# Routed experts on blocks of expert-sorted rows in place of all experts for all tokens

### Which function is being tuned?

```python
scores = sigmoid(x @ router_weight.T)            # 16 experts in 4 groups
s = scores + e_bias                              # 2 groups by the sum of their best two,
topk = top_k(where(group_mask, s, 0.0), 2)       # then 2 experts
w = take(scores, topk); w = w / (w.sum() + 1e-20)
combine = zeros(T, 16).at[rows, topk].add(w)
h1 = einsum('th,ehi->tei', x, w_up)              # 256 -> 128
a = relu2(h1) * combine[:, :, None]              # relu2(x) = relu(x)**2
routed = einsum('tei,eih->th', a, w_down)        # 128 -> 256
shared = relu2(x @ shared_up) @ shared_down      # 256 -> 512 -> 256
out = x_residual + routed + shared
```

### What was edited?

Each token's normalised row is written twice, by indirect DMA, to a DRAM buffer `sorted_rows`, at positions that put the rows of one expert together, each expert starting on a multiple of 128. There are at most 2 x 16 + 16 - 1 = 47 blocks of 128 rows; all 47 are computed, in 12 groups of four. A block's expert is read into a PE register, which addresses its weights in SBUF. Block results go to `routed_rows` in DRAM, come back by 32 indirect DMAs (two rows for each token), are scaled by the token's weights and added. Before that, the four batches compute only the shared experts; the routing is done once for all 2048 tokens. `attend` also stores zeros to `sorted_rows` at 20 of its steps. Normalised rows are kept in the place of `attn`. Cut to its core:

```diff
+def rows_of(D, K, b):
+    return entries(K.attn, b * D.G, D.G).rearrange("p g w -> p (g w)").rearrange("p (t e) -> p t e", e=D.E)
...
+                    sp.dma_start(S.sorted[bass.ds(i * 3 * P, 3 * P), :].rearrange("(p r) e -> p r e", p=P),
+                                 K.zeros_b[:, :].bitcast(F32).unsqueeze(1).to_broadcast([P, 3, D.E])).then_inc(K.zeroed, 16)
...
+            def load_sorted(g):
+                n = group_blocks(g)
+                if g >= 3:
+                    sp.wait_ge(M.turned_in, g - 2)
+                sp.dma_start(M.rows[:, g % 3, 0:n], S.sorted[4 * g * P:(4 * g + n) * P, :].rearrange(
+                    "(s p) e -> p s e", p=P)).then_inc(sorted_loaded[g % 3], 16)
+            def store_routed(g):
+                n = group_blocks(g)
+                sp.wait_ge(M.copied_a, g + 1)
+                sp.wait_ge(M.copied_d, g + 1)
+                sp.dma_start(S.routed[4 * g * P:(4 * g + n) * P, :].rearrange("(s p) e -> p s e", p=P),
+                             M.y[g % 2][:, 0:n]).then_inc(y_stored[g % 2], 16)
...
+            pool.wait_ge(K.zeroed, 16 * 20)
+            pool.wait_ge(M.placed_ready, 1)
+            for b in range(B):
+                pool.wait_ge(K.rows_normed, TB * (b + 1))
+                for t in range(TB):
+                    for k in range(2):
+                        at = b * TB + t
+                        pool.indirect_dma_start(
+                            out=S.sorted, out_offset=bass.IndirectOffsetOnAxis(ap=M.pos[:, k, at:at + 1], axis=0),
+                            in_=rows_of(D, K, b)[:, t], in_offset=None).then_inc(M.scattered, 16)
+            for g in range(NG):
+                pool.wait_ge(M.rectified, g + 1)
+                if g >= 2:
+                    pool.wait_ge(M.turned_mid, g - 1)
+                n = group_blocks(g) * P
+                pool.tensor_tensor(M.act[:, g % 2, 0:n], M.relu[:, g % 2, 0:n], M.relu[:, g % 2, 0:n], ALU.mult
+                                   ).then_inc(M.squared, 1)
+            pool.wait_ge(y_stored[0], 16 * ((NG + 1) // 2))
+            pool.wait_ge(y_stored[1], 16 * (NG // 2))
+            pool.wait_ge(M.hidden_done, NG)
+            for b in range(B):
+                for t in range(TB):
+                    for k in range(2):
+                        at = b * TB + t
+                        pool.indirect_dma_start(
+                            out=gathered_rows[:, 2 * at + k, :], out_offset=None, in_=S.routed,
+                            in_offset=bass.IndirectOffsetOnAxis(ap=M.pos[:, k, at:at + 1], axis=0)
+                        ).then_inc(gathered[b], 16)
...
+            for g in range(NG):
+                group_relu(g)
+                if g + 1 < NG:
+                    group_high(g + 1)
+                if g >= 1:
+                    copy_a(g - 1)
+                act_high(g)
+            copy_a(NG - 1)
...
+            def shared_add(b):
+                dve.wait_ge(M.down_done, b + 1)
+                for pair in range(2):
+                    rows = entries(K.x_sb, b * TB + 2 * pair, 2).rearrange("p t e -> p (t e)")
+                    dve.tensor_tensor(rows, rows, M.ps_o[pair][:, :], ALU.add).then_inc(M.shared_added, 1)
...
+            for b in range(B):
+                last = b == B - 1
+                if not last:
+                    mean_square(dve, D, K, M, b + 1)
+                    head_scale(dve, D, K, M, b + 1)
+                    norm_heads(dve, D, K, M, b + 1)
+                low(b, 0)
+                if not last:
+                    heads_low(dve, D, K, M, b + 1)
+                for n in range(1, NS):
+                    low(b, n)
+                if not last:
+                    add_rows(dve, D, K, M, b + 1)
+                    row_stats(dve, D, K, M, b + 1)
+                    norm_rows(dve, D, K, M, b + 1)
+                shared_add(b)
+                if not last:
+                    rows_low(dve, D, K, M, b + 1)
...
+            dve.wait_ge(M.scored, 1)
+            link(dve.tensor_tensor(M.biased[:, :, :], M.score[:, :, :],
+                                   K.bias[:, :].unsqueeze(1).to_broadcast([P, NT, NE]), ALU.add))
...
+            for k in range(2):
+                link(dve.tensor_reduce(M.top_val[:, :], M.biased[:, :, :], AX.X, ALU.max))
+                link(dve.tensor_tensor(M.key[:, :, :], M.biased[:, :, :], over(M.top_val[:, :], NE), ALU.is_equal))
+                link(dve.tensor_tensor(M.key[:, :, :], M.key[:, :, :],
+                                       M.order[:, :].unsqueeze(1).to_broadcast([P, NT, NE]), ALU.mult))
+                link(dve.tensor_reduce(M.top_val[:, :], M.key[:, :, :], AX.X, ALU.max))
+                link(dve.tensor_tensor(M.hot[:, k], M.key[:, :, :], over(M.top_val[:, :], NE), ALU.is_equal))
+                if k == 0:
+                    link(dve.scalar_tensor_tensor(flat(M.biased[:, :, :]), flat(M.hot[:, k]), FAR,
+                                                  flat(M.biased[:, :, :]), ALU.mult, ALU.add))
+            dve.tensor_tensor(M.chosen[:, :, :], M.hot[:, 0], M.hot[:, 1], ALU.add).then_inc(M.chosen_ready, 1)
+            dve.wait_ge(M.counted_done, 1)
+            ranks = M.ps_x[1][:, 0:(NT + 1) * NE].rearrange("p (t e) -> p t e", e=NE)
+            link(dve.tensor_tensor(M.counted[:, :, :], ranks[:, NT].unsqueeze(2).to_broadcast([P, NE, NT]),
+                                   M.full[:, :].unsqueeze(1).to_broadcast([P, NE, NT]), ALU.is_gt))
+            link(dve.tensor_reduce(M.blocks[:, :], M.counted[:, :, :], AX.X, ALU.add))
+            link(dve.tensor_tensor(M.upto[:, :, :], M.blocks[:, :].unsqueeze(1).to_broadcast([P, NE, NE]),
+                                   M.before[:, :, :], ALU.mult))
+            link(dve.tensor_reduce(M.base[:, :], M.upto[:, :, :], AX.X, ALU.add))
+            link(dve.tensor_tensor(M.place[:, :, :], ranks[:, 0:NT],
+                                   M.base[:, :].unsqueeze(1).to_broadcast([P, NT, NE]), ALU.add))
+            link(dve.tensor_tensor(M.placed[:, :, :, :], M.hot[:, :, :, :],
+                                   M.place[:, :, :].unsqueeze(1).to_broadcast([P, 2, NT, NE]), ALU.mult))
+            link(dve.tensor_reduce(M.pos_sum[:, :, :].rearrange("p k t -> p (k t)"),
+                                   M.placed[:, :, :, :].rearrange("p k t e -> p (k t) e"), AX.X, ALU.add))
+            dve.tensor_copy(M.pos[:, :, :], M.pos_sum[:, :, :]).then_inc(M.placed_ready, 1)
...
+            for b in range(B):
+                dve.wait_ge(gathered[b], 16 * 2 * TB)
+                for k in range(2):
+                    if k == 1:
+                        dve.wait_ge(M.combined, 2 * TB * b + TB)
+                    for t in range(TB):
+                        at = b * TB + t
+                        row = entry(K.x_sb, at)
+                        dve.scalar_tensor_tensor(row, gathered_rows[:, 2 * at + k, :], M.share[:, k, at:at + 1],
+                                                 row, ALU.mult, ALU.add).then_inc(M.combined, 1)
...
+            def down(b):
+                pe.wait_ge(M.low_done, NS * b + NS)
+                if b:
+                    pe.wait_ge(M.shared_added, 2 * b)
+                for t in range(TB):
+                    for n in range(NS):
+                        ins = matmul3(pe, M.ps_o[t // 2][:, (t % 2) * E:(t % 2 + 1) * E],
+                                      [M.act_hl[:, low, n, t * P:(t + 1) * P] for low in range(2)],
+                                      [w[:, n, E:2 * E] for w in (K.ffn_h, K.ffn_l)],
+                                      start=n == 0, stop=n == NS - 1)
                 ins.then_inc(M.down_done, 1)
...
+            for b in range(B):
+                last = b == B - 1
+                up(b, 0)
+                if b == 0:
+                    pe.wait_ge(M.rw_low, 1)
+                    logits(0)
+                up(b, 1)
+                if not last:
+                    turn_heads(pe, D, K, M, b + 1)
+                up(b, 2)
+                up(b, 3)
+                if not last:
+                    pe.wait_ge(M.logits_copied, b + 1)
+                    project_heads(pe, D, K, M, b + 1)
+                down(b)
+                if not last:
+                    turn_rows(pe, D, K, M, b + 1)
+                    logits(b + 1)
...
+            def turn_in(g):
+                pe.wait_ge(sorted_loaded[g % 3], 16 * (g // 3 + 1))
+                if g >= 1:
+                    pe.wait_ge(M.xg_low, KC * g)
+                for c in range(KC):
+                    for n in range(group_blocks(g)):
+                        ins = pe.transpose(M.ps_t[c][:, n * P:(n + 1) * P], M.rows[:, g % 3, n, c * P:(c + 1) * P],
+                                           K.ident[:, :])
+                ins.then_inc(M.turned_in, 1)
+            def owners(g):
+                return [bass.ds(pe.value_load(M.owner[0:1, 4 * g + n:4 * g + n + 1], min_val=NS, max_val=D.NX - 1), 1)
+                        for n in range(group_blocks(g))]
```

(246 more changed lines are left out.)

484 lines of the change are left out of this document (154 added, 330 removed).

### What did one profiled run look like?

One profiled execution on the slowest core, in us unless ns is written; L12 is line 12 of the kernel. 1 busy time (PEld: TensorE's weight loads), 2 busy tenths in 40 slices (PEclk: granted clock), 3 DMA queues, 4 the chain that ended last, 5 costly groups with the idle time before them and its releaser, 6 DMA issues. The chain is left out here.

```text
span 758.6 us, 13727 instructions
## 1 busy us (share of the span) xinstructions
PE 679.7 (90%) x4059; PEld 473.5 (62%) x4091; DVE 515.0 (68%) x989; ACT 352.0 (46%) x511; POOL 279.9 (37%) x373
## 2 busy tenths in 40 slices
PE   2988998999999999999999866889898879897996
PEld 1874654665666566666665544666676667676774
DVE  5845664777777777777777435678577768666765
ACT  2441453665666566555556632334433434343342
POOL 9100133444444444333334353234233333242442
PEclk9995798999999999999999998899999999999999
DMA  5463384222212221211111101521231114211530
GB/s 167 161 216 111 99 314 139 59 67 74 74 54 72 74 71 54 60 47 43 38 50 59 57 1 35 93 69 29 57 98 55 43 33 107 69 41 27 127 97 29
DMA packets 50117, 60.14 MB, mean 79 GB/s; under 512 B 6224, under 2 KB 29280, under 8 KB 50080
## 3 DMA queue, kind: packets, MB, share of 16 engines
q1 hardware_dynamic: 48416, 58.64, 27.0%
q10 hardware_dynamic: 1664, 1.07, 0.5%
HBM read 42.12 MB, written 17.04 MB: 78 GB/s over the span
## 5 line engine op out<-in xcount | busy, mean ns | idle before, releaser
L844 DVE TENSOR_REDUCE attend_neg_max<-attend_ps_m 128x1 f32<-128x512 f32 (+3 forms) x352 | 220.5, 640 | 105.5 <-PE attend_ps_m L946 96.6
L780 ACT ACTIVATE attend_probs<-ps_s 128x1024 f32<-128x1024 f32 x160 | 161.4, 1022 | 135.1 <-PE ps_s L930 135.1
L719 POOL TENSOR_SCALAR_AFFINE_SELECT attend_probs<-attend_probs 128x512 f32<-128x512 f32 x128 | 80.0, 637 | 256.8 <-ACT attend_probs L780 256.8
L942 PE MATMUL attend_ps_m<-k_ring,q_ring 96*128 96x256 f32 (+3 forms) x512 | 168.1, 385 | 6.8 <-DVEq L835 5.4
L1178 POOL TENSOR_TENSOR experts_act<-experts_relu,experts_weight 128x512 f32<-128x512 f32 x64 | 85.6, 1338 | 149.4 <-ACT experts_relu L1244 125.8
L1118 DVE TENSOR_TENSOR k_ring<-experts_act,k_ring 128x512 fp32r<-128x512 f32 x76 | 85.5, 1125 | 71.3 <-ACT k_ring L1250 68.4
L942 PEld LDWEIGHTS attend_ps_m<-k_ring,q_ring 96*128 96x128 f32 x512 | 88.1, 197 | 72.9 <-issue 42.9
L930 PE MATMUL ps_s<-q_ring,k_ring 128*128 128x384 f32 (+3 forms) x512 | 123.0, 353 | 5.7 <-issue 5.3
L1244 ACT ACTIVATE experts_relu<-experts_ps_h 128x512 f32<-128x512 f32 x80 | 47.8, 598 | 140.9 <-PE experts_ps_h L89 140.9
L968 PE MATMUL attend_ps_pv<-attend_probs,v_ring 128*17 128x512 f32 (+3 forms) x1024 | 93.9, 440 | 1.7 <-POOL attend_probs L719 1.6
L930 PEld LDWEIGHTS ps_s<-q_ring,k_ring 128*128 128x128 f32 x512 | 79.5, 197 | 10.5 <-issue 7.5
(11 more groups left out here) (173 smaller groups left out, 854.1 us busy)
## 6 DMA issues: line engine op xcount, KB each, us to landing
experts_weight<-comb_rows SPq DMA_DIRECT2D x64, 256.0 KB, 3.3
k_ring<-k_halves SPq DMA_DIRECT2D x32, 192.0 KB
q_ring<-q_halves SPq DMA_DIRECT2D x128, 48.0 KB
q_halves<-ffn_h SPq DMA_DIRECT2D x8, 512.0 KB, 4.2
k_halves<-ffn_h SPq DMA_DIRECT2D x8, 512.0 KB, 4.6
values<-v_stage SPq DMA_DIRECT2D x4, 544.0 KB, 6.0
v_ring<-values SPq DMA_DIRECT2D x32, 68.0 KB, 1.8
q_halves<-ffn_l SPq DMA_DIRECT2D x8, 256.0 KB, 3.4
```

The source lines that it names most:

```text
L719: pool.affine_select(out=view, in_=view, pattern=[[0, SH], [1, P]], compare_op=ALU.is_ge, fill=0.0, base=0, channel_multiplier=-1).then_in ...
L780: act.activation(M.probs[:, u], M.ps_s[:, parity], ACT.Exp).then_inc(M.exp_done, 1)
L844: dve.tensor_reduce(M.neg_max[:, tile, heads[0]:heads[-1] + 1], M.ps_m[(NF * j + f) % 2][:, 0:len(heads) * (tile + 1) * P] .rearrange("p ( ...
L942: pe.matmul(ps[:, n * n_k:(n + 1) * n_k], K.q_ring[0:3 * ROWS, j, s, tile * P:(tile + 1) * P], K.k_ring[0:3 * ROWS, j, 0:n_k], start=n == ...
```

### How long did it take before?

| | |
|---|---|
| measured | 759.21 us |
| profiled execution's span | 758.6 us |
| PE busy | 679.7 us (90%) |
| DVE busy | 515.0 us (68%) |
| ACT busy | 352.0 us (46%) |
| POOL busy | 279.9 us (37%) |
| DMA | 60.14 MB, mean 79 GB/s |

### What happened to the run time?

Run time went up by 2.4%.

The kernel takes 778.21 us (median of 4 runs, 776.06 to 782.12) against 759.44 us before (median of 4, 759.18 to 762.44): a ratio of 1.0236, interval 1.0196 to 1.0276. Of the executions of one kernel, those more than 1.5% above its fastest are left out of the ratios here; only the kernel with the routing put first has such, two of nine.

What follows compares the result with a forecast made beforehand. The prediction took the stages behind attention to run in series, with POOL issuing indirect DMAs one after another: 443 + 95 + 18 + 76 + 15 + 102 = 749 us, predicted as 750 us, range 700 to 820.

Steps and rivals of the forecast that it cites:

- the sign: Whole kernel: faster than before at 750 us; chances faster 0.52, the same 0.04, slower 0.44.
- shared experts and the open chain: Behind attention: shared experts with the next batch's chain no longer hidden, 25 us for three batches, 20 for the last: 95.
- the sum (749 us): Whole kernel: expert stage start at 443 us plus serial stages of 95, 18, 76, 15 and 102 us.
- The indirect DMAs, 1.2 us each: Sorted rows out and back: 64 issued one after another by POOL, 1.2 us each, 38 us each way.
- the way to lose: Indirect DMAs on POOL at 1.6 us each, no engine working beside them: 26 us more, kernel 775 us; slower 0.44.
- The blocks, 8.5 us a group and 102 us: Block stage: 12 groups of four, matmuls and transposes near 6.5 us, four register loads at 0.5 us each.
- Routing: After shared experts: some 30 chained DVE operations at about 0.5 us, with the counting matmuls: 18 us.
- Loads, stores and combine: Around the indirect DMAs and blocks: loads, stores and the last combine, 15 us.
- the zero stores: In attention: added stores move 8 MB where DMA is mostly idle, and cost nothing.
- PE's clock after the scatter as the cause: Experiments' rival for the block stage: low PE clock is the main cause; filling PE should gain over 18 us; no chance given.

### Why was the prediction wrong?

**Main cause of the outcome.** The kernel is slower because rows go out to DRAM and back by 64 indirect DMAs, which POOL issues one after another at 1.26 us each while PE stands idle: 80.6 us for the 64, 99.5 us with the landings, the first load, the last store, the combine and the output. The dense expert work saved only 84.4 us (315.4 us before; 231.0 us for shared experts, routing and blocks after). Shown by taking half of the indirect DMAs away, with all block work kept: 738.2 us, 40.0 us less, and faster than the 759.4 us of before. In the gather, bytes are not the price: with rows of 256 bytes instead of 1 KB there the kernel took 778.7 us. The trips are the largest cost but not the only one that decides the sign: with each block's expert fixed instead of read into a PE register the kernel took 752.5 us, which is below the kernel before too.

**The step that failed: shared experts and the open chain, forecast at 95 us, measured 107.8.** It carries 12.8 of the 26.5 us by which the sum (749 us) misses the span (775.7), and it is the only term whose miss alone is larger than the 9 us by which the forecast lay under the kernel before. The path was right: the next batch's norms, projection and transposes lay open behind only four shared slices. Their price was too low. The first three batches took 27.9, 29.7 and 25.9 us instead of 25 each, 8.5 us over; the last took 24.3 instead of 20, 4.3 over. What the runs show in its place:

- The 24 router matmuls of each batch, which the sum doesn't name, took 5.0, 4.5, 3.5 and 2.7 us, in all 15.7. At full clock throughout they would have taken 10.8 (four times 2.7).
- PE had a granted clock of 0.83 on average here, against 0.95 in the expert stage of the kernel before. In six traces in which this stage is the same program, it took 105.1 to 108.5 us in the four with 0.83, 110.4 us with 0.80 and 112.2 us with 0.78.
- PE waited 18.1 us for DVE in it (8.6 before the down products, 6.0 before the router matmuls, 3.5 before transposes).

These overlap, and no run took one of them away, so how the 12.8 us divide among them stays open.

**The order on DVE: a cost in the kernel, hardly one of the forecast's misses.** DVE takes its instructions in order, and the last addition of shared experts stood before the routing: scores ready at 544.2 us, routing begun at 553.0. With the routing put first the kernel took 768.8 us, 9.4 us less. In two profiled executions with the same granted clock (0.78) the routing began 103.7 us into the stage with that order and 112.2 us without, 8.5 us earlier. The forecast had added the two stages one behind the other as well, so of its misses this can belong only to the 4.3 us that the last batch took over its 20.

**The indirect DMAs, 1.2 us each: right in mechanism, lucky in size.** They were 1.26 us, and 76 us in the sum were 80.6. The forecast picked 1.2 between a quarter of the landing time of a plain 512 KB load (0.9 us) and the landing time of a 128 KB one (2.1 us). Landings don't set the pace here: they took 2.4 and 2.8 us, beyond that bracket, and lay under the next issues. The pace is POOL's own, 0.96 us of work and 0.30 between two. The forecast gave 1.6 us each as the way to lose; the kernel lost at 1.26, since the other terms left no room. The Trainium skill, "Perfetto Trace Analysis", section "DMA Instruction — SWDGE (GPSIMD)", says that the end that the profiler reports for such an instruction is when its descriptors are generated, not when the data has moved. By that rule the trace agrees: 0.96 us for the instruction, and the last scatter landed 2.4 us after its start.

**The blocks, 8.5 us a group and 102 us: near in the sum (105.8 us), partly by errors that offset.** The forecast had 6.5 us of matmuls and 2 us of register reads in a group. With fixed experts and a clock of 1.00 a group took 5.8 us, less than 6.5. The reads were about right where PE ran at full clock: idle stretches of up to 2.3 us before the next group's transposes, 16.5 us in nine of them. Against that stands the clock, which the forecast did not price: the first three groups, near half clock, took 9.2 us each. Taking the reads away gave 25.7 us, more than the 16.5, since the low clock among the later groups went too (granted clock 1.00 instead of 0.85 from about 645 to 700 us).

**The rest.** Routing 17.4 us against 18. Loads, stores and combine 18.9 us against 15. Blocks 3.8 us over, indirect DMAs 4.6 over. The expert stage began 2.0 us later: its first matmul comes at 443.2 us in the one trace before, and between 444.1 and 446.7 us in the seven of kernels with the zero stores. DMA share in attention is up (0.59 instead of 0.47 from 100 to 150 us), but that the zero stores, forecast to cost nothing, cause the 2.0 us is not shown. Nearly all misses went one way: 2.0 + 12.8 - 0.6 + 4.6 + 3.9 + 3.8 = 26.5 us. The sum was within 3.5% of the span; the sign was taken from a margin of 9 us in a sum with two terms that no row priced (indirect DMAs and register reads) and one priced without its waits.

**PE's clock after the scatter as the cause: no.** With PE filled with surplus matmuls through the whole scatter, so that the blocks began at full clock, the kernel took 776.4 us (one run), 2 us less and within the spread; one group was faster, then the clock fell again. The low clock inside the stages does cost time, as the two paragraphs on shared experts and on blocks say, but no run changed it alone.

### What carries over to other kernels?

Before sparsity replaces dense work, put the price of moving the rows beside the saved time: count the indirect DMA instructions, not the bytes, and ask which engine has work while they are issued. Stages in series pay every edge (last landing, first load, last store), and an in-order queue pays for the instruction in front: put what starts the next stage before what only has to be done sometime. Work that was hidden under the dense part has to be priced by itself once that part is gone, every small matmul of it named. When a forecast's margin is smaller than what its unpriced terms may be off by, its sign is not known.

### What did the runs show of the hardware?

- An indirect DMA of 128 rows costs POOL 0.95 to 0.96 us and 0.30 us to the next one, in the gather for 256-byte and 1 KB rows alike. The first two of the scatter are dearer (1.92 and 1.25 us), those of the gather hardly (1.00 and 0.96).
- Short matmuls don't get cheaper in step with their columns. Successive fp32r matmuls start 0.11 us apart with 16 columns (router) and with 128 (blocks), 0.12 us with 256 and 0.23 us with 512, at full clock. The hidden layer of a block, with 128 columns, so costs nearly twice as much per column as the dense form with 512. Three of them at work in the kernel after (start us, duration us):

```profile
702.22 0.27 PE L89 MATMUL experts_ps_h<-ffn_h,q_ring 128*128 x1
702.33 0.28 PE L87 MATMUL experts_ps_h<-ffn_l,q_ring 128*128 x1
702.44 0.27 PE L88 MATMUL experts_ps_h<-ffn_h,q_ring 128*128 x1
```

- After 43.6 us of unbroken matmuls at a granted clock of 1.00, 3.4 us of idle time were followed by 26.5 us at 0.55; without that idle time the first group (7.3 us) ran at 0.87 and the next 27 us at 0.72. In the block stage gaps of 1.3 to 2.3 us per group went with a mean clock of 0.85; without them it was 1.00.
